# Four of each twenty distance columns of a sampled attention computed on ScalarE from the sample point

## What was changed

ScalarE computes four of each twenty columns of distances itself, as |ix - key| in one activation per column: input the key numbers, scale -1, bias the sample point of each partition. GpSimd's difference and ScalarE's whole-half absolute value shrink to sixteen columns (1232 elements). Since ScalarE now reads the sample points, VectorE's next write of them waits for the absolute value instead of the difference.

```diff
+    TAKEN = CH - 4
...
-                            wait_earlier(dve, dist[x][l + 1], n[0])
+                            wait_earlier(dve, absol[x][l + 1], n[0])
...
                 def absolute(l, p, h, n, x):
                     act.wait_ge(dist[x][l], n[1])
-                    nc.scalar.activation(flat(half(hat[l], x)), flat(half(hat[l], x)), ACT.Abs).then_inc(absol[x][l], 1)
+                    taken = flat(half(hat[l], x)[:, 0:TAKEN, :])
+                    nc.scalar.activation(taken, taken, ACT.Abs)
+                    for j in range(TAKEN, CH):
+                        c = (2 * h + x) * CH + j
+                        last = nc.scalar.activation(half(hat[l], x)[:, j, :], k["iota"][:, :], ACT.Abs, bias=ix[p][:, c:c + 1], scale=-1.0)
+                    last.then_inc(absol[x][l], 1)
...
-                    nc.gpsimd.tensor_tensor(half(hat[l], x), bc(ix[p][:, c0:c0 + CH], 2, S2), bc(k["iota"][:, :], 1, CH), ALU.subtract
-                                            ).then_inc(dist[x][l], 1)
+                    nc.gpsimd.tensor_tensor(half(hat[l], x)[:, 0:TAKEN, :], bc(ix[p][:, c0:c0 + TAKEN], 2, S2), bc(k["iota"][:, :], 1, TAKEN),
+                                            ALU.subtract).then_inc(dist[x][l], 1)
```

## The computation

```python
loc_x = jnp.mod(ref + off + loc, sign_lens[:, None, None, None])
xg = loc_x / (key_len - 1) * 2.0 - 1.0
ix = ((xg + 1.0) * key_len - 1.0) / 2.0
x0 = jnp.floor(ix)
dx = ix - x0
i0 = x0.astype(jnp.int32)
i1 = i0 + 1
w0 = (1.0 - dx)[..., None]
w1 = dx[..., None]
sk = 0.5 * (w0 * _gather_pad0(Kh, i0) + w1 * _gather_pad0(Kh, i1))
sv = 0.5 * (w0 * _gather_pad0(Vh, i0) + w1 * _gather_pad0(Vh, i1))
scores = jnp.einsum('bhqd,bhqkd->bhqk', Qh / math.sqrt(HD), sk)
attn = jax.nn.softmax(scores, axis=-1)
ctx = jnp.einsum('bhqk,bhqkd->bhqd', attn, sv)
```

## The kernel as it stood

| | before |
|---|---|
| time, median of 3 | 6066.46 us |
| profiled execution: time / span | 6080.59 us / 6078.8 us |
| stretch of the sampled attention | 5128 to 5905 us, 777 us |
| busy in it: TensorE / VectorE / ScalarE / GpSimd | 635.63 / 632.78 / 529.26 / 702.28 us |
| mean granted clock of TensorE in it | 0.90 |
| GpSimd's difference L1725, 128x1540 | 128 times, median 2.791 us |
| ScalarE's absolute value L1659, 128x1540 | 128 times, median 1.487 us |
| TensorE's sum of one half, ten matmuls (L1424) | 2.87 us (at 5572.12), 5.30 us (at 5546.86) |

### One profiled run, no edit

One profiled execution on the slowest core, in us unless ns is written; L12 is line 12 of the kernel. 1 busy time (PEld: TensorE's weight loads), 2 busy tenths in 40 slices (PEclk: granted clock), 3 DMA queues, 4 the chain that ended last, 5 costly groups with the idle time before them and its releaser, 6 DMA issues. The chain is left out here.

```text
span 6078.8 us, 164755 instructions
## 1 busy us (share of the span) xinstructions
PE 4948.0 (81%) x61363; PEld 3112.6 (51%) x61363; DVE 4734.2 (78%) x9229; ACT 3930.7 (65%) x11573; POOL 2713.4 (45%) x1990
## 2 busy tenths in 40 slices
PE   3665899989988998899899989997954946888875
PEld 2222455555555555555555555554743735555543
DVE  3777899689968996899689969996778745888864
ACT  3775788578857885788578848884432513777751
POOL 4766344344434443444344434443000034999960
PEclk8777999999999999999999999998986967999987
DMA  1000444334424442444244424441000021000000
GB/s 48 2 2 1 111 119 116 83 102 118 118 77 106 116 116 78 107 118 115 75 109 117 118 69 116 118 117 44 1 28 1 0 44 37 0 0 0 0 0 14
DMA packets 304540, 404.56 MB, mean 67 GB/s; under 512 B 95343, under 2 KB 124229, under 8 KB 304070
## 3 DMA queue, kind: packets, MB, share of 16 engines
q1 hardware_dynamic: 302022, 397.05, 24.8%
q0 software_dynamic: 2304, 4.74, 0.2%
HBM read 33.54 MB, written 9.47 MB: 7 GB/s over the span
## 5 line engine op out<-in xcount | busy, mean ns | idle before, releaser
L1241 POOL TENSOR_TENSOR p_sq<-p_qn,p_tabB 128x512 f32<-128x512 f32 x768 | 1359.6, 1790 | 1697.5 <-DVE p_qn L939 1697.5
L1146 ACT ACTIVATE ps<-ps,p_nm 128x64 f32<-128x64 f32 x3072 | 892.0, 296 | 237.2 <-DVE p_nm L957 236.5
L726 PE MATMUL ps<-p_wqkv,p_zT 128*128 128x512 f32 x1536 | 766.5, 622 | 167.7 <-DVE k_z L975 165.1
L1146 ACT ACTIVATION_READ_ACCUMULATOR ps<-ps,p_nm 128x1 f32 x3072 | 663.3, 216 | 0.0
L917 DVE TENSOR_REDUCE p_ss<-p_sq 128x16 f32<-128x1024 f32 x384 | 467.4, 1217 | 58.2 <-ACT p_sq L1124 36.6
L952 DVE TENSOR_TENSOR p_rope<-p_rope,p_sq 128x1024 f32<-128x1024 f32 x384 | 471.2, 1227 | 37.3 <-POOL p_sq L1241 9.7
L939 DVE TENSOR_TENSOR p_qn<-ps,p_rn 128x1024 f32<-128x1024 f32 x384 | 468.1, 1219 | 25.1 <-issue 24.5
L726 PEld LDWEIGHTS ps<-p_wqkv,p_zT 128*128 128x128 f32 x1536 | 265.4, 193 | 433.7 <-issue 428.1
L945 DVE TENSOR_TENSOR p_rope<-p_qn,p_tabA 128x1024 f32<-128x1024 f32 x384 | 470.4, 1225 | 13.1
L1120 ACT COPY p_vx<-ps 128x512 f32<-128x512 f32 x768 | 461.6, 601 | 29.0 <-PE ps L732 24.6
L740 PE MATMUL ps<-k_ident,p_rope 128*128 128x128 f32 x3072 | 420.7, 281 | 66.9 <-DVE p_rope L952 42.8
(11 more groups left out here) (436 smaller groups left out, 10591.4 us busy)
## 6 DMA issues: line engine op xcount, KB each, us to landing
p_vwin<-p_vx SPq DMA_DIRECT2D x2304, 128.0 KB
p_vwin<-p_vx SPq DMA_DIRECT2D x768, 64.0 KB
p_wqkv<-in_L_ffn_Wqkv_dram SPq DMA_DIRECT2D x18, 512.0 KB
p_fz<-k_z SPq DMA_DIRECT2D x48, 127.0 KB
p_wo<-in_L_ffn_Wo_dram SPq DMA_DIRECT2D x6, 512.0 KB
p_sorted_x<-p_unused SPq DMA_DIRECT2D x10, 258.0 KB
p_xg<-p_sorted_x SPq DMA_DIRECT2D x10, 258.0 KB, 3.1
k_moe_w<-in_L_ffn_W_dram SPq DMA_DIRECT2D x1, 2048.0 KB
```

The source lines that it names most:

```text
L726: last = nc.tensor.matmul(ps[:, 2 * l + j, :], zT[p][:, :], wqkv[:, j, h, :], start=True, stop=True)
L1146: last = nc.scalar.activation(own, own, ACT.Exp, bias=nm[l][:, one], accum_out=den[l][:, one])
L1241: last = nc.gpsimd.tensor_tensor(out[:, :, :, half * H2:(half + 1) * H2], qn[l][:, :, :, (1 - half) * H2:(2 - half) * H2], bc(tabB[:, :, h ...
```

## Timing with the edit

The kernel needs nearly the same time, 0.35% more.

| | before | after |
|---|---|---|
| time, median of 9 runs | 6068.36 us (6062.9 to 6085.59) | 6094.59 us (6083.09 to 6099.06) |
| ratio, 95% interval | | 1.0035 (1.0022 to 1.0047) |
| profiled execution: time / span | 6080.59 / 6078.8 us | 6083.21 / 6081.5 us |
| busy from 5200 to 5840 us: TensorE / VectorE / ScalarE / GpSimd | 539.85 / 539.08 / 450.49 / 599.57 us | 522.35 / 527.91 / 504.09 / 529.52 us |
| mean granted clock of TensorE from 5200 to 5840 us | 0.92 | 0.92 |

The kernel lost 26 us. The profiled execution after is the second fastest of its nine, and the one before lies 12 us above its median, so their spans show less of the loss than the medians; what counts in them is the sampled attention, which began 14 us later in the one before. From the first difference to the last weighting this stage took 758 us before (5132.91 to 5890.75) and 775 us after (5119.03 to 5893.8).

The account below looks back on a forecast made before the run. The prediction took the loop of ScalarE's copy and TensorE's transpose and sum as the bound: 11.55 us per unit against 11.7 us, 0.15 us x 64, about 10 us gained, so 6057 us, 8 in 10 between 6030 and 6082 us.

Parts of the forecast that it names:

- GpSimd drops off the path: Sampled attention: GpSimd, the fullest engine there, was to fall to 10.0 us per unit and no longer set the pace.
- 71 us ceiling: Most the change could gain: 0.56 us off each GpSimd difference, 1.12 us per unit, over 64 units.
- +0.58 us per half: ScalarE's added time: four small activations, 0.84 us, less 0.26 us for the shorter absolute value.
- The ring becomes about 11.2 us per unit at full clock: Loop of ScalarE and TensorE, from 10.5 us (h = 0) and 10.9 us (h = 1), lengthened by ScalarE's added work.
- 13 us at the lower clock, for about a fifth of the units: Loop of ScalarE and TensorE after the change, when TensorE's sum takes 5.30 instead of 2.87 us.
- 11.55 us on average: Predicted time per sampled-attention unit after the change, mixing about 11.2 us at full clock with 13 us at the lower one.
- one at 12.3 us: Loop of ScalarE and TensorE before the change, read from the timeline with a 5.30 us sum at the lower clock.
- Now 11.7 us: Time of a sampled-attention unit before the change, put as following from GpSimd's work and its idle time.
- GpSimd's 11.1 us: GpSimd's work per unit before the change: two differences and two weightings, 711 us in all.
- 54 us of idle time: GpSimd's total wait for the softmax weights in the sampled attention before the change.
- The named way to the slow side: Small activations at 0.30 us each, all exposed: loop 12.0 us per unit, kernel 6085 us; any slower outcome got 0.22.

## Looking back

### Why the prediction was wrong

The forecast was 6057 us, a gain of about 10 us, with 6030 to 6082 us as the range; the kernel took 6094.59 us against 6068.36 us.

In what follows the ring is the loop of ScalarE's copy of a summed half, TensorE's transpose and next sum, and ScalarE's in-order work up to its next copy. A pair is the time of two units, from one such copy to the fourth behind it. It is undisturbed when each of TensorE's four sums takes its usual 2.8 us, and disturbed when one or two of them take 4 to 5.5 us at the lower clock (long sums). Each sequence has two units, h = 0 and h = 1, and each unit two halves, half 0 and half 1. In ScalarE's order the absolute value of half 0 stands ahead of a copy that waits for TensorE, and that of half 1 behind it.

**Main cause.** The change gives ScalarE four more starts per half on an in-order path that, together with the clock, already set the pace. With the same 308 elements done in one activation instead of four, and nothing else changed, the kernel took 6042.1 us; with four it took 6094.6 us. With ScalarE's extra work alone and GpSimd untouched it took 6099.9 us, 34 us more than before. GpSimd's shorter difference is worth 24 us by itself (6041.3 us) but only some 5 us, not clear of noise, once ScalarE's work is there. Part of the loss is the ring: an undisturbed pair grew from 21.25 to 22.29 us, and with one activation in place of four it took 21.59 us, 22 of the 52 us between those two kernels. Most of the rest goes, by the traces, with the lower clock, which took back what GpSimd had won: 25 long sums before, 12 with GpSimd's difference shortened alone, 26 after.

**"GpSimd drops off the path, and most of the 71 us ceiling is lost": right.** What it left out is that at full clock GpSimd had only just been on it: its instructions, gapless, come to 21.90 us per pair in the kernel before, and with its difference shortened alone the pairs at full clock take 21.7 us on average. The difference fell by 0.52 us where 0.56 us was said. GpSimd's wait for the softmax weights rose from 53.8 to 98.7 us, and 39.4 us of waiting for the sample points came on top.

**"Activations with a bias column start 0.21 us apart at 77 elements, +0.58 us per half": too small.** They start 0.25 us apart (four take 1.09 us with the last one's 0.35 us), and from the absolute value to the hat 2.25 us pass instead of 1.52 us, +0.73 us per half. The Trainium skill, "ScalarE: Activation LUTs", section "What ACT_TABLE_LOAD costs", states about 280 ns plus 0.833 ns per element for an activation whose bias is a per-partition column, and about 93 ns of overlap between neighbours. By that page an estimate is 344 ns for 77 elements and 251 ns from start to start; the trace agrees, with 349 ns and 0.25 us.

**"The ring becomes about 11.2 us per unit at full clock": right, in part by luck.** Undisturbed pairs of units took 22.29 us after, 11.15 us per unit, against 21.25 us before. The forecast came to that with a price per half that was too small, 0.58 instead of 0.73 us, from a full-clock ring that was taken a little too long, 10.7 instead of 10.6 us per unit. Behind the copy of an h = 1 unit ScalarE's stretch grew from 5.02 to 5.77 us, with almost nothing to hide it; the absolute value ahead of the copy hides most of its growth in the wait for TensorE's sum. Small activations in half 0 alone added 0.16 us to an undisturbed pair, in half 1 alone 0.65 us, in both 0.82 us.

**"13 us at the lower clock, for about a fifth of the units: 11.55 us on average": this step failed.** This is the term for the lower clock: 1.8 us more (13 less 11.2) in a fifth of the units, 0.35 us per unit on average. A fifth of TensorE's sums were long indeed (26 of 128, and 25 before), but they fell into 20 of the first 30 pairs after, hardly ever into both units of one, so that a third of the units or more were lengthened, and each lengthened pair took 25.01 us, 2.7 us more than an undisturbed one. Both the fraction and the price were too small: the mean pair is 24.10 us, 12.05 us per unit and not 11.55, and the lower clock costs 0.9 us per unit. The 0.5 us between 12.05 and 11.55, times 64 units, is 32 of the 38 us by which the forecast missed. The kernel before could have shown it: from every second copy to the next, 23 of its 63 units take 12.2 us or more, ten of them 13.9 us or more, where the forecast read one at 12.3 us.

**"Now 11.7 us" against 11.55 us: a comparison of unlike numbers.** The 11.7 us before was measured and held all its disturbed units (23.45 us per pair, 11.73 per unit); the 11.55 us after was built from a full-clock ring with too few of them. Built in that way the kernel before comes out at 0.8 x 10.7 + 0.2 x 12.3 = 11.0 us, and the change as a loss of 0.55 us per unit, 35 us. The 11.7 us does not follow from GpSimd's 11.1 us and its 54 us of idle time either, as it was put: these make 12.0 us. The ring's growth alone, 22.29 less 21.25, is 1.04 us per pair or 33 us over 32 pairs, on the slow side; the pairs' mean excess over the undisturbed one fell by 0.39 us, 12 us back: +21 us in the profiled stage by this reckoning, beside 17 us measured from its first to its last GpSimd instruction and 26 us between the medians.

**The named way to the slow side, small activations at 0.30 us each and all exposed: not what happened.** Each took 0.25 us, part of it hidden, and the kernel was still slower than the 6085 us given for that case. The 12.0 us per unit of that case does not come out of its terms: 10.7 us and twice 0.94 us (4 x 0.30 less 0.26) make 12.6 us before any lower clock.

### What to carry to other kernels

Before moving work off an engine that looks full, find the in-order ring that the receiving engine sits in and price the move there, in starts as much as in elements: four activations of 77 elements cost ScalarE 0.73 us more than the elements inside one longer instruction, one activation of 308 only 0.17 us. Compare a rebuilt unit with the measured one under the same conditions, undisturbed with undisturbed, and add the lower clock's share as measured and not as a guessed fraction. A split of such a change into its halves may mislead by total times alone: small activations in half 0 cost 16 us by the medians, in half 1 nothing (6 us less), in both 53 us, while the undisturbed pairs of the traces very nearly added up (0.16 + 0.65 against 0.82 us).

### What was not expected of the hardware

TensorE's granted clock changed from variant to variant, and with it the time: 0.92 before and after, 0.96 with GpSimd's difference shortened, 0.99 with small activations in half 1 alone, all from 5200 to 5840 us. The number of long sums went 25, 26, 12 and 6. The kernel with the longer undisturbed pair (22.12 us) was thereby as fast as the one with the shorter (21.47 us). Nearly all of GpSimd's 24 us came this way too, since its shorter difference left undisturbed pairs as they were (21.25 and 21.47 us). The Trainium skill, "TensorE: Matmul & The Clock Gate", section "What's actually happening", says that how busy TensorE has been sets the gate; the two levels are in these traces, at 1.00 and 0.50, but a mean busy share does not order these variants: 519.51 us busy at a clock of 0.99, 534.30 us at 0.96 and 522.35 us at 0.92 (the kernel after). At full clock the same work, 53.74 us of TensorE in three pairs, filled 82.9% of the time in the kernel with 12 long sums and 81.0% in the one with 6. Why the clock falls in one and not in the other stays open.
